# Layer 1's edge product on VectorE in every step, and the works of all steps placed anew

### What does this kernel compute?

```python
def layer0(x, mask, adj, dist, W_qkv, W_out, b_out):          # 8 heads of 64
    dots = einsum('bhid,bhjd->bhij', q, k) * scale             # masked
    attn = softmax(dots) * 0.33
    attn = attn + 0.33 * adj + 0.33 * exp(-dist)               # dist is adj here
    return einsum('bhij,bhjd->bhid', attn, v) @ W_out + b_out

def layer1(X, A, Wv, bv, aw, ab, Wk, bk):
    Xw = X @ Wv + bv
    e = leaky_relu(sj[:, None, :] + si[:, :, None] + ab, 0.2)  # sj, si = Xw @ aw
    alpha = A * exp(e)                                         # the edge product
    transition = alpha / (sum(alpha, -1) + 1e-12)
    H = 0
    for k in range(3):
        H += X @ Wk[k] + bk[k]
        X = transition @ X
    return relu(H)

x = layernorm(x + layer0(x, nodemask, adj, adj, ...))
x = layernorm(x + layer1(x, adj, ...))
```

### Which lines change?

The product of layer 1's edge exponentials with the adjacency goes from GpSimd to VectorE in every step that has layer 1. The jobs and side works of all lists get other slots, and the first step gets lists of its own in place of the shared ones. ScalarE gets further waits: before it overwrites the queries and keys it waits for the scores that read them, and the split of the next graph's input waits for the values' job as well as the last key's. In the diff the lists of the last step, which are also placed anew, are left out.

```diff
@@ -23,52 +23,58 @@
 
 
 LAYER0_JOBS = [
-    (0.5, "query", 1), (1, "key", 1), (3, "value", 0), (3.25, "value", 1), (3.5, "value", 2), (6.5, "value", 3),
-    (8.25, "query", 2), (8.75, "key", 2), (19.5, "query", 3), (20, "key", 3)]
+    (0, "query", 1), (0, "value", 0), (1, "value", 1), (3, "key", 1), (5.25, "query", 2), (6.25, "value", 2),
+    (8, "value", 3), (8.75, "key", 2), (19, "query", 3), (20.25, "key", 3)]
 
 LAYER1_JOBS = [
-    (6.5, "out_product", 0), (6.75, "out_product", 1), (10, "x1_transpose", 0), (10.5, "x1_transpose", 1),
-    (12.5, "hop0", 0), (12.75, "hop0", 1), (14.25, "hop0", 2), (14.75, "hop0", 3), (15.5, "hop12", 0),
-    (15.5, "source_score", 0), (16, "hop12", 1), (20, "hop12", 2), (21, "hop12", 3), (22.25, "diffuse2", 0),
-    (22.5, "diffuse2", 1), (24, "diffuse2", 2), (24.25, "diffuse2", 3), (26.25, "diffuse1", 0),
-    (26.5, "diffuse1", 1), (26.75, "diffuse1", 2), (28.5, "diffuse1", 3)]
+    (6.25, "out_product", 0), (6.5, "out_product", 1), (10.25, "x1_transpose", 0), (10.75, "x1_transpose", 1),
+    (12, "hop0", 0), (12, "hop0", 1), (14, "hop0", 2), (14.5, "hop0", 3), (15, "hop12", 0),
+    (15.5, "source_score", 0), (16.5, "hop12", 1), (20.25, "hop12", 2), (20.75, "hop12", 3),
+    (22.25, "diffuse2", 0), (22.75, "diffuse2", 1), (23, "diffuse2", 2), (24.5, "diffuse2", 3),
+    (26.65, "diffuse1", 0), (28, "diffuse1", 1), (30.4, "diffuse1", 2), (30.9, "diffuse1", 3)]
 
 NEXT_JOBS = [
-    (26.75, "query", 0), (29.25, "key", 0)]
+    (26.75, "query", 0), (30.9, "key", 0)]
 
 LAYER0_SIDE = [
-    (0, "edge_exp", 2), (0, "edge_mask", 2), (1, "edge_exp", 3), (2, "edge_sum", 2), (2, "edge_sum", 3),
-    (3, "edge_mask", 3), (15, "head_split", 0), (24, "head_split", 1), (30, "head_split", 2),
-    (31, "keep_value", 0)]
+    (0, "edge_sum", 2), (4, "edge_exp", 2), (5, "edge_exp", 3), (5, "edge_mask", 2), (6, "edge_mask", 3),
+    (6, "edge_sum", 3), (15, "head_split", 0), (21, "head_split", 1), (29, "head_split", 2),
+    (30, "keep_value", 0)]
 NEXT_SIDE = [
-    (20, "x_split", 0), (24, "x_split", 1), (25, "edge_sum", 0), (27, "edge_sum", 1), (28, "edge_exp", 0),
-    (30, "edge_exp", 1), (31, "edge_mask", 0), (31, "edge_mask", 1)]
+    (20, "x_split", 0), (22, "edge_sum", 0), (22, "x_split", 1), (29, "edge_exp", 0), (30, "edge_exp", 1),
+    (31, "edge_mask", 0), (31, "edge_sum", 1), (31, "edge_mask", 1)]
 LAYER1_SIDE = [
     (5, "head_split", 3), (7, "stats0", 0), (7, "stats0", 1), (8, "moments0", 0), (10, "normalize0", 0),
-    (16, "edge_score", 0), (16, "alpha_exp", 0), (17, "edge_score", 1), (17, "alpha_exp", 1),
-    (17, "alpha_split", 0), (18, "edge_score", 2), (19, "alpha_exp", 2), (19, "edge_score", 3),
-    (20, "alpha_split", 1), (20, "alpha_exp", 3), (20, "alpha_split", 2), (22, "alpha_split", 3),
-    (25, "hop1_split", 0), (25, "hop1_split", 1), (29, "moments1", 0), (31, "normalize1", 0)]
+    (16, "edge_score", 0), (16, "alpha_exp", 0), (16, "edge_score", 1), (16, "alpha_exp", 1),
+    (18, "alpha_split", 0), (18, "edge_score", 2), (19, "edge_score", 3), (19, "alpha_exp", 2),
+    (19, "alpha_exp", 3), (20, "alpha_split", 1), (20, "alpha_split", 2), (20, "alpha_split", 3),
+    (25, "hop1_split", 0), (25, "hop1_split", 1), (31, "moments1", 0), (31, "normalize1", 0)]
 
 FIRST_JOBS = [
-    (5.25, "att_product", 0)]
+    (0, "value", 0), (0, "att_product", 0), (1, "query", 1), (1.5, "value", 1), (2.25, "key", 1),
+    (2.5, "value", 2), (6, "value", 3), (6.75, "query", 2), (10, "key", 2), (16.25, "query", 3),
+    (19.5, "key", 3), (29.75, "query", 0), (30.9, "key", 0)]
 FIRST_SIDE = [
-    (1, "setup_hop12", 0), (8, "setup_hop12", 1), (8, "setup_hop0", 0), (9, "setup_out", 0),
-    (13, "setup_out", 1), (17, "setup_hop0", 1), (20, "setup_out", 2), (24, "setup_out", 3)]
+    (0, "edge_exp", 2), (0, "edge_mask", 2), (1, "edge_exp", 3), (3, "edge_mask", 3), (3, "edge_sum", 2),
+    (5, "setup_hop0", 0), (7, "setup_out", 0), (7, "setup_hop12", 0), (7, "edge_sum", 3), (13, "setup_out", 1),
+    (15, "head_split", 0), (15, "setup_out", 2), (17, "setup_hop12", 1), (18, "x_split", 0), (19, "x_split", 1),
+    (20, "setup_out", 3), (22, "edge_sum", 0), (23, "setup_hop0", 1), (23, "head_split", 1),
+    (27, "keep_value", 0), (27, "edge_exp", 0), (27, "edge_sum", 1), (29, "head_split", 2), (31, "edge_exp", 1),
+    (31, "edge_mask", 0), (31, "edge_mask", 1)]
 
...
 SPLITS = ("x_split", "query", "key", "x1_transpose", "hop12", "head_split", "head_half", "hop1_split")
@@ -90,10 +96,11 @@
 
 
     def __init__(self, layer0, layer1, following, first=False, last=False):
-        jobs = ((LAYER0_JOBS if layer0 else []) + (LAYER1_JOBS if layer1 and not last else []) +
-                (NEXT_JOBS if following else []) + (FIRST_JOBS if first else []) + (LAST_JOBS if last else []))
-        side = ((LAYER0_SIDE if layer0 else []) + (LAYER1_SIDE if layer1 and not last else []) +
-                (NEXT_SIDE if following else []) + (FIRST_SIDE if first else []) + (LAST_SIDE if last else []))
+        if first or last:
+            jobs, side = (FIRST_JOBS, FIRST_SIDE) if first else (LAST_JOBS, LAST_SIDE)
+        else:
+            jobs = (LAYER0_JOBS if layer0 else []) + (LAYER1_JOBS if layer1 else []) + (NEXT_JOBS if following else [])
+            side = (LAYER0_SIDE if layer0 else []) + (LAYER1_SIDE if layer1 else []) + (NEXT_SIDE if following else [])
         self.last = last
         self.jobs = sorted(jobs, key=lambda j: j[0])
         self.layer0, self.layer1 = layer0, layer1
@@ -775,7 +782,7 @@
                 elif name == "x_split":
                     x_turned_loaded.wait(act, s, 1, 16, back=-1)
                     if plan.layer0:
-                        job_done.wait(act, s, plan.order["key", HEADS // 2 - 1] + 1)
+                        job_done.wait(act, s, max(plan.order["key", HEADS // 2 - 1], plan.order["value", NT - 1]) + 1)
                 elif name == "hop1_split":
                     hop1_written.wait(act, s, 2 * index + 2)
                     job_done.wait(act, s, plan.order["diffuse2", NT - 1] + 1)
@@ -790,6 +797,13 @@
                         job_done.wait(act, s, plan.order["out_product", 1] + 1)
                 if name == "hop12":
                     nc.scalar.activation(hop1[:, index, :], bank[plan.bank[name, index]][:, 0:D], ACT.Copy)
+                if name in ("query", "key"):
+                    if index >= 2:
+                        scores_done.wait(act, s, 2 * NT * (index - 1))
+                    elif index == 0 and s >= 0:
+                        scores_done.wait(act, s, 2 * NT * (HT - 1))
+                    elif s > 0:
+                        scores_done.wait(act, s, UNITS, back=1)
                 high, _ = parts(name, index)
                 nc.scalar.activation(high, whole(plan, name, index), ACT.Copy).then_inc(high_written.sem, 1)
 
@@ -1010,12 +1024,11 @@
                         for t in (1, 3):
                             normalize_rows(s, y, y, rstd1, shift1, shift1_written, t).then_inc(last_rows[t], 1)
                 elif name == "alpha_exp":
-                    if plan.last:
-                        weights = edge[:, index, :]
-                        alpha_exp_written.wait(dve, s, index + 1)
-                        adj_loaded[index].wait(dve, s, 1, 16, back=1)
-                        nc.vector.tensor_tensor(weights, weights, adj_t[:, index, :], ALU.mult
-                                                ).then_inc(alpha_written.sem, 1)
+                    weights = edge[:, index, :]
+                    alpha_exp_written.wait(dve, s, index + 1)
+                    adj_loaded[index].wait(dve, s, 1, 16, back=1)
+                    nc.vector.tensor_tensor(weights, weights, adj_t[:, index, :], ALU.mult
+                                            ).then_inc(alpha_written.sem, 1)
                 elif name == "att_product":
                     b = bank[plan.bank[name, index]]
                     job_done.wait(dve, s, plan.order[name, index] + 1)
@@ -1158,12 +1171,6 @@
                             edge_high.wait(pool, s, index + 1)
                             nc.gpsimd.tensor_tensor(edge_lo[:, index, :], weights, f32(edge_hi[:, index, :]), ALU.subtract
                                                     ).then_inc(edge_split.sem, 1)
-                        elif name == "alpha_exp" and not plan.last:
-                            weights = edge[:, index, :]
-                            alpha_exp_written.wait(pool, s, index + 1)
-                            adj_loaded[index].wait(pool, s, 1, 16, back=1)
-                            nc.gpsimd.tensor_tensor(weights, weights, adj_t[:, index, :], ALU.mult
-                                                    ).then_inc(alpha_written.sem, 1)
 
             step(-1, BEFORE)
             step(0, FIRST)
```

More of the change, by code:

```diff
@@ L59 @@
-LAST_JOBS = [
[5 rows of a table removed]
-LAST_SIDE = [
[L67 to L71, removed]
```

(10 more changed lines are left out.)

### Where does the old version spend its time?

How to read it: one execution, slowest core, us unless ns; L and a number is a source line. 1 busy time by engine, 2 the same in 40 slices (tenths; PEclk the granted TensorE clock), 3 DMA queues, 4 the chain that set the end, 5 groups by cost and what they waited for, 6 DMA issues and landing times.

```text
span 1589.3 us, 29525 instructions
## 1 busy us (share of the span) xinstructions
PE 1496.4 (94%) x10120; PEld 1143.9 (72%) x10120; DVE 1291.2 (81%) x3876; ACT 1084.9 (68%) x2430; POOL 373.2 (23%) x322
## 2 busy tenths in 40 slices
PE   7899999999999999999999999999999999999986
PEld 5567777676777777777777777777777777777765
DVE  6979878798897978879688797988879798797864
ACT  5768676676766768667686766767667686676843
POOL 1014112131221313113141121313213141131301
PEclk9999999999999999999999999999999999999999
DMA  6011010111102011010110101111010110100100
GB/s 209 8 42 41 28 49 21 56 41 55 28 14 69 28 56 41 28 42 28 55 41 28 49 21 60 37 55 34 21 55 28 56 41 27 43 28 14 41 14 14
DMA packets 45203, 65.34 MB, mean 41 GB/s; under 512 B 3584, under 2 KB 23680, under 8 KB 45056
## 3 DMA queue, kind: packets, MB, share of 16 engines
q1 hardware_dynamic: 45056, 63.46, 12.9%
HBM read 55.06 MB, written 8.39 MB: 40 GB/s over the span
## 4 chain that ended last, share of the span: by engine, by line
PE 44%; DVE 28%; issue 22%; ACT 4%; POOL 1%; DMA 1%; SPq 0%; DVEq 0%; ACTq 0%; POOLq 0%
DVE probs L970 12%; PE job_bank L501 10%; PE job_bank L502 8%; PE job_bank L503 8%; PE score_bank L684 6%; PE out_bank L720 6%; PE turned_bank L694 5%; DVE x_lo L988 2%; DVE exp_bias L953 1%; DVE row_inv L962 1%; DVE head_lo L988 1%; DVE y L1053 1%; DVE k_lo L988 1%; POOL edge_lo L1159 1%; DVE stats L1034 1%
## 5 line engine op out<-in xcount | busy, mean ns | idle before, releaser
L953 DVE CUSTOM_DVE_ANT_0 probs<-score_bank,column_bias,row_neg_scale 128x512 f32<-128x512 f32 x512 | 381.6, 745 | 146.2 <-issue 145.5
L856 ACT ACTIVATE probs<-probs,exp_bias 128x512 f32<-128x512 f32 x512 | 368.9, 720 | 150.7 <-DVE exp_bias L953 150.0
L970 DVE SCALAR_TENSOR_TENSOR probs<-probs,row_inv,edge_row 128x512 f32<-128x512 f32 x512 | 437.0, 853 | 0.0
L864 ACT ACTIVATE turned<-turned_bank 128x512 f32<-128x512 f32 x512 | 302.5, 591 | 152.9 <-PE turned_bank L694 152.8
L694 PE MATMUL turned_bank<-ident,probs 128*128 128x128 f32 x2048 | 288.5, 277 | 5.4 <-ACT turned L864 5.4
L694 PEld LDWEIGHTS turned_bank<-ident,probs 128*128 128x128 f32 x2048 | 238.8, 142 | 55.1 <-issue 31.7
L1154 POOL TENSOR_TENSOR edge_row<-edge_row,adj_row 128x512 f32<-128x512 f32 x64 | 91.7, 1434 | 505.8 <-ACT edge_row L808 505.8
L720 PE MATMUL out_bank<-turned,value 128*64 128x256 f32 x1536 | 186.9, 385 | 1.1 <-DVE head_lo L988 1.1
L684 PE MATMUL score_bank<-k_hi,q_hi 64*128 64x512 f32 x512 | 130.3, 504 | 58.2 <-DVE exp_bias L953 53.0
L501 PE MATMUL job_bank<-hop_hi,edge_hi 128*128 128x258 f32 (+1 forms) x480 | 142.6, 297 | 6.1 <-POOL edge_lo L1159 6.1
L720 PEld LDWEIGHTS out_bank<-turned,value 128*64 128x64 f32 x1536 | 101.6, 136 | 58.9 <-issue 15.7
(11 more groups left out here) (180 smaller groups left out, 3125.1 us busy)
## 6 DMA issues: line engine op xcount, KB each, us to landing
adj_row<-in_adj_dram SPq DMA_DIRECT2D x16, 1024.0 KB, 6.6
adj_t<-in_adj_t_dram SPq DMA_DIRECT2D x64, 256.0 KB, 2.6
x_turned<-in_x_t_dram SPq DMA_DIRECT2D x16, 512.0 KB, 4.6
mix<-in_x_dram SPq DMA_DIRECT2D x16, 512.0 KB, 3.8
out_dram<-y SPq DMA_DIRECT2D x15, 512.0 KB, 3.1
adj_t<-in_L_gnn_W_qkv_dram SPq DMA_DIRECT2D x2, 512.0 KB, 5.9
mask_in<-in_nodemask_dram SPq DMA_DIRECT2D x16, 64.0 KB, 3.5
edge<-in_L_gnn_W_qkv_dram SPq DMA_DIRECT2D x1, 512.0 KB, 8.2
```

Source lines behind the costliest of these rows:

```text
L856: nc.scalar.activation(half, half, ACT.Exp, bias=exp_bias[:, u % 2:u % 2 + 1], scale=-1.0, accum_out=row_sum[:, i:i + 1]).then_inc(exp_wri ...
L864: nc.scalar.activation(turned[:, u % 2, :, i * P:(i + 1) * P], turned_bank[u % 2][:, :].rearrange("p (j i) -> p j i", j=NT), ACT.Copy).the ...
L953: nc.vector.tensor_tensor_reduce(out=unit_probs(s, u), in0=score_bank[u % 2][:, :], in1=column_bias[:, :], scale=row_neg_scale[:, i:i + 1] ...
L970: nc.vector.scalar_tensor_tensor(out=unit_probs(s - back, u), in0=unit_probs(s - back, u), scalar=row_inv[:, i:i + 1], in1=edge_row[:, til ...
```

### How long did it take before?

| what | us |
|---|---|
| time, median of 3 (lowest to highest) | 1590.77 (1589.1 to 1592.0) |
| the profiled execution's own time | 1591.06 |
| its span in the profile | 1589.3 |
| TensorE (PE) busy | 1496.4 (94%) |
| VectorE (DVE) busy | 1291.2 (81%) |
| ScalarE (ACT) busy | 1084.9 (68%) |
| GpSimd (POOL) busy | 373.2 (23%) |
| from one step's first edge product to the next's (138.97 to 234.75) | 95.78 |
| DMA, mean of the span | 41 GB/s |

### Did it help?

The kernel now needs 2.4% less time.

The changed kernel takes 1551.47 us (median of 4, 1550.44 to 1554.95) against 1590.83 us before: a ratio of 0.9757, with a 95% interval of 0.9739 to 0.9776.

A forecast was written before the change was run, and what follows sets the result against it. TensorE was taken to set the pace in steps with both layers. Taking 1 us off each of about 14 steps and 2 us off the first gave 1590.8 - 14 - 2 = 1575 us, range 1558 to 1594 us.

The forecast's parts named there:

- The step of the stretched additions: VectorE's edge additions: each product on GpSimd stretches one by 0.8 to 1.0 us; VectorE gets back 3.2 to 4 us.
- The term for the waits: TensorE's waits for negated scores, about 3.1 us of a step: a third goes, 1 us in about 14 steps, 14 us.
- The first step: Step without layer 1, not held by TensorE alone: with its works in places of its own, 2 us less.
- The last step: Final step, where the product is already on VectorE: its new places were counted as nothing.
- The way to a slower kernel: Slot 16: VectorE stands still behind ScalarE's exponentials, 1.6 us over 14 steps on top, 1613 us; chance of slower 0.20.

### Why was the prediction wrong?

**The direction was right and the main cause was not.** The forecast put the gain down to the product's move: GpSimd would stretch fewer of VectorE's edge additions, and VectorE would reach the scores earlier. With the product moved alone, and every work left in its place, the kernel took 1593.6 us against 1590.7 us before, 0.2% more. With the works placed anew and the product left on GpSimd it took 1550.6 us, against 1551.5 us for the whole change. The cause of the gain is the placement: TensorE no longer runs out of work. At each step end it had stood 2.57 us for the negated scores, and its granted clock had then been 0.50, for 3.4 us at eleven of 14 step ends and for 6.8 us at three. In the changed kernel the last diffusion products and the next graph's key product lie there, the pause is 0.83 us and the clock stays at 1.00. Step by step that is 96.17 us to 92.92 us, of which 1.80 us is TensorE's busy time (the clock) and 1.45 us its idle time. As far as the forecast rested on the product, its right direction was luck.

**The step of the stretched additions held in part, and was worth nothing.** The forecast said that a product on GpSimd stretches an edge addition on VectorE, one each, and that VectorE gets back about what the product costs. In the kernel before, 92 of the 512 additions took over 0.8 us, and all of them began while GpSimd was at work; only 30 began under one of the 60 products, and these took some 1.0 us more than the median. With the product alone moved, the 512 additions fell from 437.0 to 396.5 us, while the products on VectorE rose by 54.5 us (3.7 to 58.2 us), so its load rose by a little, 10.8 us (1291.2 to 1302.0 us). The page "SBUF — State Buffer" of the Trainium skill, in its section "SBUF: two separate sides", says that VectorE, where an instruction reads two tensors from SBUF (the on-chip memory), and GpSimd, where its own reads SBUF, hold a shared pair of ports by turns, for a whole instruction; the shrinking additions agree. What the forecast missed is that TensorE gained nothing by it: from 200 to 1400 us it waited 8.3 us less for the scores and 8.9 us more for the edge weights. The low part of the last of these came no sooner, 65.7 us behind the column mask, a work of VectorE at the step's start, against 65.5 us before (medians of twelve steps). In the whole change the additions are not shorter than before (852 and 853 ns): 109 of them take over 0.8 us, again all begun under GpSimd, whose other works lie elsewhere now. VectorE's load rose by 28.7 us (1291.2 to 1319.9 us), where the forecast had it hardly change.

**The term for the waits was mis-sized, and the clock was no term at all.** The forecast took the waits for the scores, about 3.1 us of a step, as delays behind stretched additions, of which a third would go, 1 us in each of 14 steps. Of the 39.2 us from 200 to 1400 us, 30.9 us were 12 pauses of 2.57 us at the step's end, in which VectorE had three other works ahead of the scores and TensorE had no job; only the other 8.3 us went with the product alone. The 14 steps gave back 45.2 us, not 14. The granted clock stood in the profile at 0.98 for a whole step, and the forecast put the missing 2% at nothing without a reason; it was 1.80 us of a step. Short stretches of the kernel before show where it lay: in 14 of 14 step ends from 100 to 1520 us the clock fell behind the pause. The page "TensorE: Matmul & The Clock Gate" of the Trainium skill tells in "HAM oscillation — how this bites in real kernels" of a kernel whose waits of some 3 to 5 us, repeated in each tile, bring the clock down each time. This trace shows the same pattern, with pauses of 2.57 us.

**What the pause and the clock are worth each.** With nine unread products put into the pause of the kernel before, the clock stayed at 1.00 and the kernel took 1576.5 us, 14 us less, although TensorE had 2.33 us more to do in each step. So about a third of the gain can be had by the clock alone; the rest, by subtraction, needs useful work in the pause. Without the fill TensorE's busy time is 1.81 us of a step less there than before, but its idle time falls by only 1.47 us, though 2.33 us of it were filled; so 0.95 us reached the end of the step. Within the kernel before, a step behind 6.8 us of half clock lasted 97.3 us and one behind 3.4 us about 95.9 us.

**No single move makes it.** With only the last two diffusion products, the next key and the moments moved in the kernel before, it took 1618.7 us: the pause came back as waits of up to 1.8 us for the key and up to 2.3 us for ScalarE. With the step's middle put back in the changed kernel it took 1602.2 us: TensorE stood 2.5 us for the last split of the edge weights. The product of these weights, on VectorE, had ended 5.2 us before ScalarE began that split, so the split's place was late and not the product. Which smallest set of moves suffices was not tried.

**The first step went the other way.** The forecast counted 2 us of gain for its own lists. It takes 7.3 us more: 78.1 us against 70.8 us. With the old lists back in the changed kernel the time was 1547.3 us, so the new ones cost about 4 us of the whole (the two intervals just overlap); the other half the second step takes back. At its start TensorE has the values' product and the attention vector's first, and VectorE is idle from 28 to 32 us while TensorE runs at a clock of 0.52; before, the clock was at 1.00 by then. **The last step**, counted as nothing, gave 3.0 us together with the step ahead of it.

**The way to a slower kernel did not come about.** It said that VectorE would stand still in slot 16 behind ScalarE's exponentials. In the changed kernel its product waits for them 2.8 us in all, over 64 products.

### What carries over to other kernels?

When the busiest engine is TensorE, look for its longest single wait and read the granted clock in short stretches behind it: a clock of 0.98 over a step hid 3.4 to 6.8 us at half speed. Fill such a pause with work that is due anyway, by moving jobs, and place all that feeds the moved jobs with them; a few idle products in the pause are a quick test of what the clock alone is worth. A change that moves work and reorders lists is two changes: measure each alone before giving either the credit.

### What did the runs show of the hardware that was not expected?

A pause of 2.57 us was followed by a halved clock at each of 14 step ends, for 3.4 us at eleven and 6.8 us at three. A pause of nearly the same length, 2.54 us in the middle of the step, in the changed kernel with that middle put back, was followed by a fall in 6 of 14 steps: behind the pause that ended at 260.0 us the clock stayed at 1.00, while from 548 to 552 us, behind the one that ended at 546.1 us, it was 0.50. With the jobs of the step's end alone moved in the kernel before, it fell at 5 of the 14 step ends behind a pause of 1.8 us, and at 5 others behind one of 2.3 us that followed it. What decides between them stays open.

The long additions on VectorE do not come with the product alone: in every kernel named here all additions of over 0.8 us (92 before, 109 after) began while GpSimd was at work. Taking the product from GpSimd shortened all 512 additions together by 40.5 us where nothing else was moved, and by 4.0 us (440.4 to 436.4 us) where the other works had new places.

In the changed first step the clock was still 0.50 after TensorE had been at work for some 12 us, from 19.5 us on:

```profile
20.00:24.00 4.00, 4.00 (x14) 2.68 (x12) 3.39 (x11) 0.81 (x2) 0.00 (x0) 0.50 0.12 47
24.00:28.00 4.00, 4.00 (x17) 3.70 (x16) 0.62 (x5) 1.81 (x4) 1.27 (x1) 0.50 0.02 4
28.00:32.00 4.00, 4.00 (x11) 2.68 (x11) 0.00 (x0) 0.86 (x2) 0.00 (x0) 0.52 0.00 0
```

TensorE's records lie back to back there. With the first step's old lists in the changed kernel the clock was at 1.00 again by 24 us. Which of the moved jobs keeps it low was not tried.
